# Ten warm-up products instead of six, two more inside the first product stage, and four weight loads that wait for the adapter's first half

## The chip, the cores and the metric

The kernel runs on all 8 cores of one Trainium2 chip. Each core computes one of the eight batch rows on its own, and no core sends anything to another. The metric is the device time in microseconds of the slowest core. Before the change it was 204.92 us (median of 3 runs, 204.58 to 205.55).

## The reference

The reference is a block of two residual steps. Only the start of the first one lies near the change:

```python
h = einsum('bsi,boi->bso', x, weight[adapter_ids])      # adapter: x 128 x 512, one 512 x 512 matrix of 8
q, k, v = h @ wq, h @ wk, h @ wv                        # 32 query heads, 8 key heads of 16
x = x + softmax(causal(q k^T / 4)) v @ wo               # first attention, 128 x 128 for each head
# second: 32 query heads of 128 over 512 cached keys and 128 new ones, in 8 groups of 4 heads
o = paged_attention(rmsnorm_rope(x @ Wq2), rmsnorm_rope(x @ Wk2), x @ Wv2, k_cache, v_cache) @ Wo2
x = x + o @ kernel + bias + low_rank_terms(o)
```

Which adapter is taken (`adapter_ids`) and which pages of the cache are read is data, so both are fetched with indirect loads (gathers) that need row numbers first.

## The kernel before, in words

The kernel writes out the order of every engine by hand, one program for each, and couples them with counting semaphores. A wait on an engine holds up everything behind it on that engine.

**SyncE (SP, lines 263 to 309)** issues the plain loads. Row identities, `xT` (the input, transposed), `smalls` and `consts` go first. Then it waits (line 282) until GpSimd has made `gate_diag`, and issues the first attention's weights `wa` in four pieces of 384 KB, one for each 128 rows of the contraction (line 284). Behind them in the same queue stand `la` (1 MB, line 285), the second attention's weights for group 1 (`w_raw`, 1.5 MB, line 270), `wo1` (1 MB), and the weights for group 0 (1.5 MB). Then SP waits for the four gathers of cached keys `k_raw` and issues `lb` (line 290); then it waits for the first group's queries (line 267) and a norm (line 292) and issues the weights of group 2 (`w_raw` again, line 270).

**GpSimd (POOL, lines 405 to 445)** computes the row numbers, gathers the adapter `lw` in two halves of 512 KB (`ld_lw0`, `ld_lw1`, line 321), makes `gate_diag`, waits for the last piece of `wa` (line 409), gathers `k_raw` (4 x 512 KB), splits the weights of group 1 into a high and a low part, waits until `k_raw` has landed (line 416), and gathers `v_raw` (4 x 512 KB).

**TensorE (PE, lines 1566 to 1599)** starts with `warm_up` (line 1114): six products on the zeros of `v_pairs`, two instructions each, which nobody reads. `cond` (line 1121) multiplies the adapter: chunks 0 and 1 after `ld_lw0`, chunks 2 and 3 after `ld_lw1`, 16 instructions each time. ScalarE copies the result to `hT`. `qkv1` (line 1132) is called for four chunks, each after its piece of `wa`; each starts with the key product on line 1137. `scores1`, `factor_a` (needs `la`), the transposes and ScalarE's exponentials follow (first attention), then `out1T` (needs `wo1`), `proj_first` (needs group 0's weights), `cached_kT(0)` (needs `k_raw`), and the eight groups of the second attention.

**VectorE (DVE, lines 792 to 833)** in the first group does four maxima and scalings, then `split_weight(2, 0)` (line 575, waits for the weights of group 2), then `cached_kT_low(1)` (line 653), which writes `KT_l`. PE waits for `KT_l` in `factor_b_sum` (line 1243) with all of the rest of the program behind it.

The lines of the start, as they stand in SP's and PE's programs:

```python
e.wait_ge(ev("po_gate"), 1)                              # SP, 282
for c in range(C):
    e.dma_start(wa[:, c, :], I["w_qkv1"][:, c, :]).then_inc(ev(f"ld_wa{c}"), 16)
...
for c in range(C):                                       # PE, cond
    e.wait_ge(ev(f"ld_lw{2 * c // C}"), 16)
```

Of the kernel before, what the change touches and what calls it, by code (L numbers as in the profile page):

```python
# [16 lines left out]
C = D // P  # L17
# [8 lines left out]
HALVES = 2  # L26
HH = KV1 // HALVES
STEPS = HALVES * R1
WARM_UPS = 6

LEAD = 3
N_ADAPTERS = 8
# [38 lines left out]
def build_program(nc, I, out):  # L71
    ctx = ExitStack()
    with ctx:
# [6 lines left out]
        def flat(ap):  # L80
            return ap.rearrange("p a b -> p (a b)")
# [95 lines left out]
        def ev(name):  # L177
            if name not in sem_of:
                sem_of[name] = ctx.enter_context(nc.semaphore(name))
            return sem_of[name]  # L180

        def since(e, name, n):
            if n >= 1:
                e.wait_ge(ev(name), n)
# [28 lines left out]
        def pool_lows(g, chunks=C):  # L213

            return C * (g - 1) + chunks
# [47 lines left out]
        def sync_program(e):  # L263
            def load_weight(g):

                if g == 2:
                    e.wait_ge(ev("pe_q_first"), 2)
                if g > 2:
                    e.wait_ge(ev("lo_w"), pool_lows(g - 2))
                e.dma_start(w_raw[g % 2][:, :, :], I["w_qkv2"][g, :, :, :]).then_inc(ev(f"ld_w{g % 2}"), 16)  # L270

            def load_output_weight(g):

                since(e, "pe_wo2", g - 1)
                e.dma_start(wo2_w[g % 2][:, :, :], I["w_o2"][g, :, :, :]).then_inc(ev(f"ld_wo2_{g % 2}"), 16)

            e.dma_start(ids[:, :], I["ids"]).then_inc(ev("ld_ids"), 16)
            e.dma_start(xT[:, :, :], I["x_t"]).then_inc(ev("ld_xT"), 16)
            e.dma_start(smalls[:, :], I["smalls"]).then_inc(ev("ld_smalls"), 16)
            e.dma_start(consts[:, :], I["consts"]).then_inc(ev("ld_consts"), 16)  # L280

            e.wait_ge(ev("po_gate"), 1)
            for c in range(C):
                e.dma_start(wa[:, c, :], I["w_qkv1"][:, c, :]).then_inc(ev(f"ld_wa{c}"), 16)
            e.dma_start(la[:, :, :], I["lora_a"]).then_inc(ev("ld_la"), 16)
            load_weight(1)
            e.dma_start(wo1[:, :, :], I["w_o1"]).then_inc(ev("ld_wo1"), 16)
            load_weight(0)
            e.wait_ge(ev("ld_k"), 16 * C)
            e.dma_start(lb[:, :, :], I["lora_b"]).then_inc(ev("ld_lb"), 16)  # L290

            e.wait_ge(ev("po_nr_x"), 2)
            load_weight(2)
            load_output_weight(0)
            e.dma_start(a_eff[:, :, RANK:], I["a_shared"]).then_inc(ev("ld_ffn"), 16)
            e.dma_start(b_eff[RANK:2 * RANK, :], I["b_shared"]).then_inc(ev("ld_ffn"), 16)
            e.dma_start(b_eff[2 * RANK:, :], I["bias"]).then_inc(ev("ld_ffn"), 16)
            e.wait_ge(ev("pe_factor_b"), 1)
            e.dma_start(kern[:, :, :], I["ffn_kernel"]).then_inc(ev("ld_ffn"), 16)
            for i in range(GROUPS):  # L300
                if i + 3 < GROUPS:
                    load_weight(i + 3)
                if i + 1 < GROUPS:
                    load_output_weight(i + 1)
            for half in range(2):
                cols = slice(D // 2 * half, D // 2 * (half + 1))
                e.wait_ge(ev("dv_y"), half + 1)
                e.dma_start(out[:, cols], y[:, cols]).then_inc(ev("st_y"), 16)
            e.wait_ge(ev("st_y"), 32)
# [785 lines left out]
        def tensor_program(e):  # L1095
# [15 lines left out]
                    last = e.transpose(t[:, P * c:P * (c + 1)], src[:, P * c:P * (c + 1)], ident)  # L1111
                return last

            def warm_up():

                e.wait_ge(ev("dv_zero"), 1)
                zeros = flat(v_pairs[:, :, :])
                for _ in range(WARM_UPS):
                    e.matmul(b7[:, 0:KV1 * 2 * HD1], zeros[:, 0:P], zeros, start=True, stop=True)

            def cond():

                e.wait_ge(ev("ld_xT"), 16)
                for c in range(C):
                    e.wait_ge(ev(f"ld_lw{2 * c // C}"), 16)
                    for o in range(C):
                        last = e.matmul(pair[o // 2][:, o % 2, 0:P], lw[:, c, P * o:P * (o + 1)], xT[:, c, :],
                                        start=(c == 0), stop=(c == C - 1))
                        if c == C - 1 and o % 2 == 1:
                            last.then_inc(ev("pe_hT"), 1)  # L1130
# [411 lines left out]
            def last_group():  # L1542
# [19 lines left out]
                for half in range(2):  # L1562
                    for c in range(KC - 2, KC):
                        pv_last(c, half)

            warm_up()
            cond()
            for c in range(C):
                qkv1(c)
# [30 lines left out]

        block = ctx.enter_context(nc.Block())
        block.sync(sync_program)
        block.gpsimd(pool_program)
        block.vector(vector_program)
        block.scalar(scalar_program)
        block.tensor(tensor_program)

# [65 lines left out]
```

## Time and profile before

| what | value |
|---|---|
| median of the runs | 204.92 us (204.58 to 205.55) |
| time of the profiled execution | 204.62 us |
| span of its slowest core (core 1) | 202.8 us |
| spans of the eight cores | 200.0 to 202.8 us |
| PE, DVE, ACT, POOL busy on core 1 | 95%, 71%, 58%, 53% of the span |

The span runs from the first to the last instruction of a core; the 1.8 us between it and the time of the same execution lie around the program. The eight cores run the same program on different data, so a comparison of their rows shows what a different moment of a landing does to the rest. Shares of busy time are averages over stages with different limits; PE's 95% doesn't say that PE sets the pace at the start. Granted clock 1.00 stands for TensorE's 2.4 GHz, 0.50 for 1.2 GHz.

### The profile page before, as it was taken

Reading aid. Unit: us, or ns where it says so; the run is one execution under the profiler, and the core shown is the slowest. Engines: PE = TensorE matmul, PEld = TensorE weight load, DVE = VectorE, ACT = ScalarE, POOL = GpSimd, SP = SyncE. Lnnn points to the kernel's source line nnn. Section 1 sums busy time; section 2 is a strip of 40 time slices with the busy share of each in tenths; the row PEclk is TensorE's granted clock in tenths of the full one; section 3 lists DMA queues with packets and bytes.
Section 4 is the critical chain, followed back from the end, with each engine's and each line's share of the span. In section 5 each row is a group of like instructions: output and inputs, shape, how many; then the busy total and the mean of one; then the engine's idle time right before and its main releaser. Section 6 shows DMA issues by size and latency. Waiting matters only on the chain.

```text
span 202.8 us, 3574 instructions; the slowest of 8 cores (200.0 to 202.8 us)
## 1 busy us (share of the span) xinstructions
PE 191.7 (95%) x1121; PEld 153.4 (76%) x1121; DVE 144.9 (71%) x386; ACT 117.6 (58%) x351; POOL 108.0 (53%) x129
## 2 busy tenths in 40 slices
PE   7469999999996999999999999999999999999994
PEld 6369544598795697698689869868986986877993
DVE  1720498426987789787998798799879887868441
ACT  2111399606485679557757765775776579474400
POOL 4202563586208683893698189359818935570000
PEclk9879999999999999999999999999999999999999
DMA  5699999569999958144350805535000500500001
GB/s 104 195 288 340 304 346 324 187 212 261 262 289 334 318 221 288 43 191 162 148 204 14 303 11 200 167 145 191 19 0 6 200 0 3 179 29 2 3 0 52
DMA packets 6356, 33.19 MB, mean 164 GB/s; under 512 B 1313, under 2 KB 1825, under 8 KB 3778
## 3 DMA queue, kind: packets, MB, share of 16 engines
q1 hardware_dynamic: 4898, 27.72, 40.9%
q0 software_dynamic: 1440, 5.24, 8.2%
q8 instruction: 9, 0.15, 0.3%
q14 instruction: 9, 0.07, 0.1%
HBM read 32.70 MB, written 0.26 MB: 163 GB/s over the span
## 4 chain that ended last, share of the span: by engine, by line
PE 82%; ACT 6%; DMA 6%; DVE 2%; another core or an unknown queue 1%; POOL 1%; issue 1%; ACTq 0%
PE bank L1411 12%; PE pair L1427 10%; ACT p L865 6%; PE bank L1374 6%; PE pair L1359 5%; PE pair L1355 5%; PE pair L1356 5%; DMA lw<-in_adapters,rows 4%; PE bank L1283 3%; PE bank L1284 3%; PE bank L1287 3%; PE pair L1374 3%; PE bank L1205 2%; PE pair L1455 2%; PE pair L1143 2%; PE bank L1395 2%
## 5 line engine op out<-in xcount | busy, mean ns | idle before, releaser
L365 POOL TENSOR_TENSOR wg_l<-w_raw,wg_h 128x768 fp32r<-128x768 f32 x24 | 43.9, 1863 | 1.8 <-DVE wg_h L575 1.3
L969 ACT ACTIVATE prob<-prob,stats 128x640 f32<-128x640 f32 x32 | 26.6, 832 | 11.6 <-DVE stats L663 11.6
L663 DVE CUSTOM_DVE_ANT_0 prob<-pair,key_mask,stats 128x640 f32<-128x640 f32 x32 | 28.1, 878 | 5.8 <-PE pair L1359 5.8
L392 POOL TENSOR_TENSOR qk<-qk,qk_sin 128x512 f32<-128x512 f32 x7 | 8.9, 1279 | 28.1 <-DVE qk_sin L591 28.0
L1427 PE MATMUL pair<-wo_w,OT 128*128 128x512 f32 x48 | 21.6, 592 | 0.0
L1355 PE MATMUL pair<-KT_h,QT_h 128*128 128x320 f32 x64 | 20.4, 319 | 0.0
L1359 PE MATMUL pair<-KT_h,QT_l 128*128 128x320 f32 x64 | 19.9, 310 | 0.1
L1356 PE MATMUL pair<-KT_l,QT_h 128*128 128x320 f32 x64 | 19.8, 309 | 0.0
L977 ACT ACTIVATE PT_h<-bank 128x512 fp32r<-128x512 f32 x26 | 15.4, 598 | 5.9 <-PE bank L1374 5.9
L402 POOL TENSOR_TENSOR V_l<-v_raw,V_h 128x512 fp32r<-128x512 f32 x8 | 11.7, 1467 | 12.0 <-ACT V_h L957 12.0
L675 DVE TENSOR_SCALAR prob<-prob,stats 128x640 f32<-128x640 f32 (+2 forms) x33 | 17.9, 565 | 0.3
L682 DVE TENSOR_TENSOR PT_l<-bank,PT_h 128x512 fp32r<-128x512 f32 x26 | 17.3, 679 | 1.1 <-ACT PT_h L977 1.1
L1374 PE MATMUL bank<-consts,prob 128*128 128x128 f32 x104 | 15.4, 273 | 0.1
L1427 PEld LDWEIGHTS pair<-wo_w,OT 128*128 128x128 f32 x48 | 8.7, 190 | 8.6 <-issue 8.6
L1374 PEld LDWEIGHTS bank<-consts,prob 128*128 128x128 f32 x104 | 12.4, 140 | 1.6 <-issue 0.3
L865 ACT ACTIVATE p<-p,nm 128x128 f32<-128x128 f32 x32 | 12.3, 387 | 1.8 <-DVE nm L521 1.3
L1411 PE MATMUL bank<-PT_h,V_h 128*128 128x512 f32 x28 | 12.9, 459 | 0.5 <-DVE qk_sin L623 0.5
L1355 PEld LDWEIGHTS pair<-KT_h,QT_h 128*128 128x128 f32 x64 | 12.0, 188 | 1.4 <-issue 0.4
L1356 PEld LDWEIGHTS pair<-KT_l,QT_h 128*128 128x128 f32 x64 | 12.0, 188 | 0.8 <-issue 0.2
L1359 PEld LDWEIGHTS pair<-KT_h,QT_l 128*128 128x128 f32 x64 | 12.0, 188 | 0.4 <-DVE QT_l L637 0.4
L1283 PE MATMUL bank<-wg_h,xT_h 128*128 128x512 f32 x28 | 11.2, 399 | 0.0
L1411 PE MATMUL bank<-PT_l,V_h 128*128 128x512 f32 x28 | 11.1, 396 | 0.0
(227 smaller groups left out, 509.7 us busy)
## 6 DMA issues: line engine op xcount, KB each, us to landing
w_raw<-in_w_qkv SPq DMA_DIRECT2D x8, 1536.0 KB, 8.7
wo_w<-in_w_o SPq DMA_DIRECT2D x8, 1024.0 KB, 5.9
wa<-in_w_qkv SPq DMA_DIRECT2D x4, 384.0 KB, 9.5
la<-in_lora_a SPq DMA_DIRECT2D x1, 1024.0 KB, 12.3
wo<-in_w_o SPq DMA_DIRECT2D x1, 1024.0 KB, 21.0
kern<-in_lora_b SPq DMA_DIRECT2D x1, 1024.0 KB
kern<-in_ffn_kernel SPq DMA_DIRECT2D x1, 1024.0 KB
xT<-in_x_t SPq DMA_DIRECT2D x1, 256.0 KB, 3.2
```

What stands on the lines that cost most here:

```text
L365: e.tensor_tensor(lo, raw, f32(hi), ALU.subtract).then_inc(ev("lo_w"), 1)
L663: e.tensor_tensor_reduce(out=prob[:, h, :].rearrange("p (a k) -> p a k", a=2), in0=pair[h % 2][:, :, 0:KEYS // 2], in1=key_mask[:, :].rear ...
L675: e.tensor_scalar(out=prob[:, h, keys], in0=prob[:, h, keys], scalar1=inv2[:, h:h + 1], scalar2=None, op0=ALU.mult).then_inc(ev("dv_norm"), 1)
L682: e.tensor_tensor(lo, pT2_bank(i, c), f32(hi), ALU.subtract)\
L865: e.activation(p1[n % 3][:, j, :], p1[n % 3][:, j, :], ACT.Exp, bias=nm1[n % 3][:, j:j + 1], scale=-1.0, accum_out=sum1[:, r, h:h + 1]).th ...
L969: e.activation(prob[:, h, :], prob[:, h, :], ACT.Exp, bias=nm2[:, h:h + 1], scale=-1.0, accum_out=sum2[:, h:h + 1]).then_inc(ev("ac_exp2"), 1)
L1355: e.matmul(o, QT_h[:, hc], KT_h[:, ks2], start=True, stop=False)
L1356: e.matmul(o, QT_h[:, hc], KT_l[:, ks2], start=False, stop=False)
L1359: last = e.matmul(o, QT_l[:, hc], KT_h[:, ks2], start=False, stop=True)
L1374: last = e.transpose(t[:, P * h:P * (h + 1)], prob[:, h, P * c:P * (c + 1)], ident)
L1411: last = e.matmul(b5, v, p, start=(c == 0 and m == 0), stop=(c == KC - 1 and m == 2))
L1427: last = e.matmul(wo2_bank(i), OT[:, P * h:P * (h + 1)], wo2_w[i % 2][:, h, :], start=(h == 0), stop=(h == R2 - 1))
```

## The change

PE's warm-up run grows from six products to ten. Two further products on zeros stand in `cond` between chunk 1 and chunk 2, ahead of the wait for the adapter's second half. SP waits for the landing of the adapter's first half, and no longer for `gate_diag`, before it issues the four pieces of `wa` and all that stands behind them. No other instruction changes its place.

```diff
-WARM_UPS = 6
+WARM_UPS = 10
+FILLERS = 2
...
-            e.wait_ge(ev("po_gate"), 1)
+            e.wait_ge(ev("ld_lw0"), 16)
             for c in range(C):
                 e.dma_start(wa[:, c, :], I["w_qkv1"][:, c, :]).then_inc(ev(f"ld_wa{c}"), 16)
...
-            def warm_up():
+            def warm_up(times):
...
-                for _ in range(WARM_UPS):
+                for _ in range(times):
                     e.matmul(b7[:, 0:KV1 * 2 * HD1], zeros[:, 0:P], zeros, start=True, stop=True)
...
                 for c in range(C):
+                    if c == C // 2:
+                        warm_up(FILLERS)
                     e.wait_ge(ev(f"ld_lw{2 * c // C}"), 16)
...
-            warm_up()
+            warm_up(WARM_UPS)
             cond()
```

## Rows read from the trace of the kernel before

**Rows 1.** Spans and mean granted clock of the cores (five of eight).
```profile
core 1: 202.8 us, clock 0.992
...
core 3: 202.1 us, clock 0.976
core 4: 200.0 us, clock 0.991
core 5: 202.0 us, clock 0.991
core 6: 202.4 us, clock 0.983
```

**Rows 2.** Chain of waits, core 1: start us, us, what.
```profile
5.48 8.85 DMA lw<-in_adapters,rows
```

**Rows 3.** Timeline, core 1, 0 to 24: start, us, instruction, count, [idle before <-releaser].
```profile
1.17 5.00 PE L1119 MATMUL bank<-v_pairs 128*128 128x256 f32 x12 [1.17 <-DVE v_pairs L457]
...
6.88 2.15 SPq L284 DMA_DIRECT2D wa<-in_w_qkv  x4
...
9.12 3.57 PE L1127 MATMUL pair<-xT,lw 128*128 128x128 f32 x16 [2.95 <-DMA lw<-in_adapters,rows]
...
14.37 2.05 PE L1127 MATMUL pair<-xT,lw 128*128 128x128 f32 x16 [1.68 <-DMA lw<-in_adapters,rows]
...
19.00 0.98 POOL L321 DMA_INDIRECT k_raw<-in_k_rows,rows  x1 [12.14 <-DMA wa<-in_w_qkv]
...
20.57 0.39 PE L1137 MATMUL bank<-hT,wa 128*128 128x128 f32 x2
```

**Rows 4.** Stretches, core 1: PE, PEld, DVE, ACT, POOL busy, clock, DMA share, GB/s.
```profile
9.00:12.30 3.30, 3.18 (x15) 3.21 (x16) 2.27 (x13) 1.68 (x3) 0.00 (x0) 0.50 0.97 247
```

**Rows 5.** Timeline, core 5, 0 to 24 us.
```profile
7.80 1.98 SPq L284 DMA_DIRECT2D wa<-in_w_qkv  x4
...
8.54 2.02 PE L1127 MATMUL pair<-xT,lw 128*128 128x128 f32 x16 [1.88 <-DMA lw<-in_adapters,rows]
...
10.91 2.05 PE L1127 MATMUL pair<-xT,lw 128*128 128x128 f32 x16 [0.35 <-DMA lw<-in_adapters,rows]
...
16.87 0.98 POOL L321 DMA_INDIRECT k_raw<-in_k_rows,rows  x1 [9.10 <-DMA wa<-in_w_qkv]
...
17.49 0.39 PE L1137 MATMUL bank<-hT,wa 128*128 128x128 f32 x2
```

**Rows 6.** Chain of waits, core 5.
```profile
46.77 12.78 DMA w_raw<-in_w_qkv
```

**Rows 7.** Timeline of SyncE's queue, line 290: core 1, then core 5.
```profile
39.76 0.33 SPq L290 DMA_DIRECT2D kern<-in_lora_b  x1
...
39.77 0.33 SPq L290 DMA_DIRECT2D kern<-in_lora_b  x1
```

**Rows 8.** Timeline of VectorE, 50 to 67 us, line 653: core 5, then core 4.
```profile
60.05 0.68 DVE L653 TENSOR_TENSOR KT_l<-pair,KT_h 128x512 fp32r<-128x512 f32 x1
...
59.50 0.69 DVE L653 TENSOR_TENSOR KT_l<-pair,KT_h 128x512 fp32r<-128x512 f32 x1 [1.84 <-ACT KT_h L937]
```

**Rows 9.** Stretches, core 5 (columns of rows 4).
```profile
60.00:66.00 6.00, 4.62 (x17) 3.32 (x18) 5.17 (x12) 0.60 (x1) 4.77 (x9) 0.72 1.03 329
```

**Rows 10.** Timeline of the start: core 3 (two rows), core 4 (one), core 6 (two).
```profile
9.55 5.44 PE L1127 MATMUL pair<-xT,lw 128*128 128x128 f32 x32 [2.89 <-DMA lw<-in_adapters,rows]
...
19.13 0.39 PE L1137 MATMUL bank<-hT,wa 128*128 128x128 f32 x2
...
18.98 0.39 PE L1137 MATMUL bank<-hT,wa 128*128 128x128 f32 x2
...
8.46 3.41 PE L1127 MATMUL pair<-xT,lw 128*128 128x128 f32 x16 [2.78 <-DMA lw<-in_adapters,rows]
...
21.37 0.39 PE L1137 MATMUL bank<-hT,wa 128*128 128x128 f32 x2
```

**Rows 11.** Stretches, core 3 (columns of rows 4).
```profile
20.00:36.00 16.00, 16.00 (x72) 8.04 (x70) 12.33 (x73) 13.86 (x68) 6.96 (x6) 0.82 1.00 333
```

## The prediction

> **What bounds the kernel now.** I began with the spans of the cores: eight copies of one program end between 200.0 and 202.8 us [rows 1], and the slowest one is the metric. So the question is what makes core 1 slow, and whether the change reaches every other core that is nearly as slow.
>
> The chain of waits of core 1 starts with a transfer: 8.85 us go by between the issue of the adapter's second half and the products on it [rows 2]. The timeline of the start shows the same from the engines' side [rows 3]. PE ends its six products on zeros at 6.17 and stands for 2.95 us, until the first half lands and it starts at 9.12. Its 16 instructions then take 3.57 us, against 2.05 us for the 16 on the second half. The reader should look at the clock beside them: from 9.0 to 12.3 us it was granted 0.50, the 1.2 GHz level, after that standstill [rows 4]. But PE stands again until 14.37, so the slow products cost nothing by themselves here: the second half of the adapter is what comes last. SP had issued the four pieces of weights at 6.88, so they and the adapter were in flight together. The last piece landed when POOL's wait ended, at 19.00; PE came to that chunk at 20.57. Weights have 1.6 us to spare, the adapter none.
>
> Core 5 shows nearly the changed program [rows 5]. By chance its weights were issued at 7.80, only 0.74 us before its first adapter half let PE start (8.54). PE was granted the high clock (16 instructions in 2.02 us), the second half was there 2.37 us after the first (10.91), the last piece landed at 16.87, and PE started its last chunk at 17.49, which is 3.1 us ahead of core 1. And yet core 5 ends at 202.0 [rows 1]. Its chain says why: 12.78 us of waiting for `w_raw`, the weights of group 2, issued at 46.77 and there at 59.55 [rows 6]. Behind them VectorE's queue holds `KT_l`, and PE waits for `KT_l`. So there are two limits, one at 20 us and one at 60 us.
>
> From the last chunk to the end, core 4 needs 200.0 - 18.98 = 181.0 us and core 6 202.4 - 21.37 = 181.0; core 1 needs 182.2, core 3 183.0, core 5 184.5 [rows 1, 3, 5, 10]. Core 3's 2.0 us more go with a granted clock of 0.82 from 20 to 36 us [rows 11]. For core 5, `KT_l` at 60.05 is 141.95 us from its end, where core 4's, at 59.50, is 140.5 from its own [rows 1, 8]: 1.45 us more, with a granted clock of 0.72 from 60 to 66 us after PE had stood waiting [rows 9].
>
> **The change part by part.** *Warm-up.* Four more products are eight instructions. The twelve took 5.00 us [rows 3], so eight take at most 3.3 us at their mean; at the high level, half of that, 1.7 us. PE stands for 2.95 us there, so they cost between nothing and 0.4 us of delay. I take 1.7 and nothing: the first of the twelve ran at the low level and pull the mean up. PE then stands for about 1.2 us; core 5 stood for 1.88 and kept the high clock [rows 5]. So I expect the 16 instructions in 2.05 us and not 3.57.
>
> *Fillers.* Two products are four instructions, by the same rows 0.8 to 1.7 us; I take 0.9. Core 5 had 0.35 us left between its two halves, so about 0.55 us comes on top. `cond` then ends near 9.12 + 2.05 + 0.9 + 2.05 = 14.1 on core 1, against 16.4. The cover of the fillers is the wait for the weights, next; if the weights came early, 0.55 to 1.35 us would be seen.
>
> *The wait on SP.* The weights are issued when the first half lands, on core 1 near 9.1 in place of 6.88, so 2.2 us later. Four more loads behind them on SP's queue (`la`, group 1's weights, `wo1`, group 0's weights) shift as well, and POOL, which waits for the last piece, issues the four `k_raw` gathers later if that piece is later. From issue to last landing the rows give 16.87 - 7.80 = 9.1 us (core 5) and 19.00 - 6.88 = 12.1 us (core 1). I take 9.1: there, as in the changed kernel, little of the adapter was still in flight. The last chunk then starts 9.1 us after the first half: core 1 at 18.2 instead of 20.57 (gain 2.3; by 12.1 it is a loss of 0.65), core 6 at 17.6 instead of 21.37 (gain 3.8), core 3 at 18.65 instead of 19.13 (gain 0.5), core 5 at 17.6, as before [rows 3, 5, 10]. `la` has no row for its landing: its delay costs between nothing and its shift, 2.2 us. I take nothing, since PE comes to it behind the last chunk, which waits for a piece issued ahead of it.
>
> By PE's path alone the cores would end at: core 1 202.8 - 2.3 = 200.5, core 6 202.4 - 3.8 = 198.6, core 3 202.1 - 0.5 = 201.6.
>
> *The load at 60 us.* An earlier start does not bring `w_raw` for group 2 forward by itself. It stands behind `lb`, the `v_raw` gathers and the end of `k_raw`, and with 46.77 as its issue core 5 still waited until 59.55. The end of `k_raw` can move later by nothing, or by up to the 2.2 us of the later issue. I take nothing: core 5's weights were issued 0.92 us after core 1's, and `k_raw` had landed at 39.77 and 39.76 [rows 7]. So a core that is early at 20 us is stopped near 60.05, as core 5 was, and ends near 202.0. I expect one of cores 1, 5 and 6 to be in this case.
>
> *The clock after the change.* Core 3's row has a third level, 0.82 of full, which cost it 183.0 - 181.0 = 2.0 us. The price to the sum, were core 1 to meet it, is from rows: 200.5 + 2.0 = 202.5.
>
> **The sum.** The end is the later of 201.6 (core 3's path) and 202.0 (a core stopped at 60 us): 202.0, which is 0.8 us under 202.8. Against its own execution of 204.62 us that is 203.8 us. The median shown is 204.92, 0.3 above that execution; against it the forecast is 0.55% faster.
>
> **The rivals.** *A, the load at 60 us does not bind.* The weights of group 2 also move forward because their issue does, and the adapter no longer shares its time in flight. For it: core 4 had `KT_l` at 59.50 with no wait for the load. Against it: rows 6. The end is then 200.5 (if the 0.82 clock stays away) to 201.6, the time 202.3 to 203.4.
>
> *B, the gain is not there.* The clock still falls on a core whose first half lands late after the zeros, or the 0.82 level takes more cores, or `la` comes late. For it: core 3's first half comes at 9.55. A low clock in the second half costs 3.57 - 2.05 = 1.5 us on that core. Core 1's path ends at 200.5 + 1.5 = 202.0 with the first, 202.5 with the second, 200.5 + 2.2 = 202.7 with the third; if the last piece takes its 12.1 us again, at 202.8 + 0.65 = 203.45. The time is 203.8 to 205.3.
>
> *C, slower: the later issue reaches the load at 60 us.* The queue holds back the whole stream by the 2.2 us; then `k_raw`, `lb`, `v_raw` and group 2's weights land 2.2 us later, core 5's case ends at 202.0 + 2.2 = 204.2, and the time is 206.0. It decides from the point at which `k_raw` lands over 0.8 us later than now, since 202.0 + 0.8 is core 1's end of today, and makes the kernel measurably slower from some 2.1 us. For it: transfers keep the queues full (247 GB/s at 9 to 12 us and 333 at 20 to 36 [rows 4, 11]), so time lost at the start isn't won back. Against it: rows 7.
>
> **How the numbers follow.** 0.5%, 1.0 us, is about what a measurement of this kernel can tell from no change. The forecast case gets 0.45: a core stopped near 60 us, 203.3 to 204.4, and about half of that is over 0.5% faster (under 203.9). A gets 0.25, all of it faster. B gets 0.20, of it 0.05 for the 0.82 clock on core 1, all but its lowest times within 0.5%, and I count it there. C gets 0.10, which I count as slower in full. That makes 0.48 faster, 0.42 the same, 0.10 slower. The range takes in A nearly to its lower end, 202.4, and B and C up to a shift of 1.6 us in core 5's case (202.0 + 1.6 + 1.8), 205.4; about 1 in 10 is left out on either side.
>
> **What would show it.** Right: on every core PE's gap ahead of `cond` shrinks to about 1 us and the 16 instructions of the first half take about 2.05 us; the issue of the weights follows that half at once; the last chunk starts near 18 us on cores 1 and 6; the chain of the slowest core names `w_raw` and line 575 near 60 us. Wrong: 3.57 us in `cond`, SP's line 290 over 1 us later than 39.8, a last chunk after 20 us, or a slowest core with no wait at 60 us.

## The result, and the profile after

The changed kernel takes 207.93 us (median, 207.17 to 210.35) beside 205.24 us (204.58 to 206.69) of the kernel before on the same chip: the ratio is 1.0116, 95% interval 1.0062 to 1.0170. It is slower by about 1.2%, where 0.55% faster was forecast, and it lies above the range. The ratio, here and below, leaves disturbed runs out. The profiled execution took 207.53 us; its slowest core is core 3, with a span of 205.7 us.

Spans and mean granted clock of four cores after the change, beside [rows 1]:

```profile
core 1: 204.3 us, clock 0.991
...
core 3: 205.7 us, clock 0.983
...
core 5: 198.4 us, clock 1.000
core 6: 202.6 us, clock 0.991
```

Core 5 is earlier than any core was before, and core 3 later than any. On the mean of the eight cores the span is 202.1 us, against 201.65 before: 0.5 us (with the 0.82 clock of [rows 11] in the figure of before). The slowest core grew by 2.9 us. So the loss is first of all one of the late cores.

The timeline of the start, core 1, then core 3, then core 5, beside [rows 3, 5, 10]. The changed lines have moved down a little: the products on zeros are L1120, `cond` L1130, the key product L1140, SP's weights L285, POOL's gathers L322:

```profile
1.18 7.04 PE L1120 MATMUL bank<-v_pairs 128*128 128x256 f32 x20 [1.18 <-DVE v_pairs L458]
...
9.97 1.85 SPq L285 DMA_DIRECT2D wa<-in_w_qkv  x4
...
10.09 2.02 PE L1130 MATMUL pair<-xT,lw 128*128 128x128 f32 x16 [1.88 <-DMA lw<-in_adapters,rows]
...
11.95 1.03 PE L1120 MATMUL bank<-v_pairs 128*128 128x256 f32 x4
...
15.36 0.46 PE L1140 MATMUL bank<-hT,wa 128*128 128x128 f32 x2 [0.59 <-DMA wa<-in_w_qkv]
...
19.83 0.46 PE L1140 MATMUL bank<-hT,wa 128*128 128x128 f32 x2
19.95 0.98 POOL L322 DMA_INDIRECT k_raw<-in_k_rows,rows  x1 [12.89 <-DMA wa<-in_w_qkv]
...
10.70 1.75 SPq L285 DMA_DIRECT2D wa<-in_w_qkv  x4
...
10.81 3.24 PE L1130 MATMUL pair<-xT,lw 128*128 128x128 f32 x16 [3.41 <-DMA lw<-in_adapters,rows]
...
20.84 0.98 POOL L322 DMA_INDIRECT k_raw<-in_k_rows,rows  x1 [13.71 <-DMA wa<-in_w_qkv]
...
21.27 0.39 PE L1140 MATMUL bank<-hT,wa 128*128 128x128 f32 x2
...
8.42 2.29 SPq L285 DMA_DIRECT2D wa<-in_w_qkv  x4
...
17.36 0.39 PE L1140 MATMUL bank<-hT,wa 128*128 128x128 f32 x2
```

On core 1 the standstill ahead of `cond` is 1.88 us instead of 2.95, the 16 instructions take 2.02 us instead of 3.57, and after the fillers (1.03 us) nothing is waited for until the first piece of weights (0.59 us). The second half of the adapter is no longer what comes last. But the first half came at 10.09, not at 9.12, the weights went out at 9.97, and the last chunk starts at 19.83: 0.74 us ahead of before. On core 3 all of this is late: first half 10.81, low clock, last chunk 21.27 against 19.13.

Bytes that moved on core 3, by stretches (columns of rows 4; the last two are DMA share and GB/s), after the change:

```profile
4.00:10.00 6.00, 3.41 (x15) 2.63 (x13) 3.33 (x15) 0.85 (x3) 2.42 (x3) 1.00 0.84 178
10.00:14.00 4.00, 3.19 (x17) 3.22 (x18) 1.39 (x10) 0.84 (x1) 0.00 (x0) 0.67 0.71 159
14.00:20.00 6.00, 5.97 (x46) 5.55 (x45) 0.00 (x0) 0.77 (x2) 0.00 (x0) 0.93 0.94 259
20.00:38.00 18.00, 17.91 (x105) 10.30 (x106) 12.85 (x75) 14.73 (x70) 9.46 (x9) 1.00 1.00 326
```

The same stretches of core 3 before the change:

```profile
4.00:10.00 6.00, 3.11 (x11) 2.06 (x10) 2.71 (x13) 0.22 (x2) 2.51 (x3) 1.00 0.88 221
10.00:14.00 4.00, 4.00 (x24) 4.00 (x23) 1.93 (x12) 1.47 (x3) 0.00 (x0) 0.57 1.00 248
14.00:20.00 6.00, 5.97 (x53) 5.78 (x53) 0.44 (x1) 0.77 (x2) 2.06 (x3) 1.00 1.01 346
20.00:38.00 18.00, 18.00 (x90) 9.62 (x90) 12.86 (x75) 15.11 (x71) 8.26 (x8) 0.84 0.98 330
```

This is where the loss is made. From 4 to 20 us the queues moved 6 x 43 + 4 x 89 + 6 x 87 = 1,136 KB less than before. From 20 to 38 us they are full in both kernels, at 326 and 330 GB/s: a stream that is short of bytes there has no room to catch up. 1,136 KB at 326 GB/s are 3.5 us. Core 3 is the worst case: on the mean of the eight cores the queues moved 4.41 MB from 4 to 20 us before the change and 3.71 MB after it (the GB/s of that stretch, times 16 us). The 0.7 MB between them are about 2.1 us at 326 GB/s.

SyncE's queue in the timeline: the issue of `lb`, which follows the landing of `k_raw`, beside [rows 7]. Core 1, then core 3, and last core 3 of the kernel before:

```profile
41.81 0.33 SPq L291 DMA_DIRECT2D kern<-in_lora_b  x1
...
42.94 0.33 SPq L291 DMA_DIRECT2D kern<-in_lora_b  x1
...
38.73 0.33 SPq L290 DMA_DIRECT2D kern<-in_lora_b  x1
```

Core 1 was at 39.76 and is at 41.81; core 3 was at 38.73 and is 4.2 us later. On the mean of the eight cores the issue of the weights moved from 7.06 to 9.88 (2.8 us) and `k_raw` from 39.28 to 41.64 (2.4 us).

The chain of waits, core 1, then core 3, beside [rows 2, 6]:

```profile
49.80 11.95 DMA w_raw<-in_w_qkv
...
46.86 15.57 DMA v_raw<-in_v_rows,rows
```

What is late here is not the issue of group 2's weights but the bytes ahead of them: core 1 issued them 1.27 us earlier than before (49.80, before 51.07), and VectorE could start on them 1.15 us later (61.77, before 60.62).

The timeline of core 3 near 60 us, beside [rows 8]:

```profile
62.45 0.63 ACT L958 ACTIVATE V_h<-v_raw 128x512 fp32r<-128x512 f32 x1 [1.81 <-DMA v_raw<-in_v_rows,rows]
62.65 0.56 DVE L576 CAST wg_h<-w_raw 128x768 fp32r<-128x768 f32 x1 [2.55 <-DMA w_raw<-in_w_qkv]
...
63.60 0.69 DVE L654 TENSOR_TENSOR KT_l<-pair,KT_h 128x512 fp32r<-128x512 f32 x1 [0.39 <-ACT KT_h L938]
...
64.44 0.59 PE L1247 MATMUL pair<-x,consts 128*32 128x256 f32 x2 [2.26 <-DVE KT_l L654]
```

The loads of group 2 and of the cached values now end the chain: VectorE stands for 2.55 us for `w_raw`, ScalarE for 1.81 us for `v_raw`, and PE for 2.26 us for `KT_l`. Before the change the wait ahead of the split of group 2's weights was over 1 us on core 5 alone [rows 6]; now it is so on five cores. PE's standstill is followed by the low clock, as on core 5 before [rows 9]: stretches of core 3, columns of rows 4.

```profile
62.00:72.00 10.00, 7.23 (x30) 4.93 (x29) 7.52 (x14) 5.18 (x11) 6.41 (x11) 0.83 0.98 336
```

`KT_l` at 63.60 is 142.1 us from the end of core 3; on the cores without such a stretch it is 140.5 us. How much of core 3's end comes from 60 us can be estimated from the rows. From the last chunk to `KT_l` it takes 40.5 us where no load holds it up (cores 4, 6 and 7 before, core 5 after), and core 3 took 42.3. So about 1.8 us come from the late loads and 1.6 us from the clock behind them; without both core 3 would have ended near 202.3, under the 202.8 of before, so its late start alone would not have made the kernel slower.

### The profile page after: what moved, and what is told of

Its sections match the earlier page's. It is cut to its first block, busy times and chain, and to the rows that moved or that the text cites. A ratio compares the mean times of both kernels' runs of the same rounds, so it can differ in the third digit from the quotient of the medians.

```text
span 205.7 us, 3598 instructions; the slowest of 8 cores (198.4 to 205.7 us)
## 1 busy us (share of the span) xinstructions
PE 195.0 (95%) x1133; PEld 156.5 (76%) x1133; DVE 144.7 (70%) x386; ACT 117.5 (57%) x351; POOL 107.9 (52%) x129
## 4 chain that ended last, share of the span: by engine, by line
PE 74%; DMA 12%; ACT 5%; POOL 4%; DVE 2%; issue 1%; ACTq 0%
PE bank L1414 12%; PE pair L1430 10%; DMA v_raw<-in_v_rows,rows 8%; PE bank L1377 6%; ACT p L866 5%; PE pair L1362 4%; PE pair L1358 4%; PE pair L1359 4%; DMA lw<-in_adapters,rows 3%; PE pair L1377 3%; PE bank L1286 3%; PE bank L1287 3%; PE bank L1290 3%; PE pair L1130 2%; PE pair L1458 2%; POOL wg_l L360 2%
## 5 line engine op out<-in xcount | busy, mean ns | idle before, releaser
L1377 PE MATMUL bank<-consts,prob 128*128 128x128 f32 x104 | 16.2, 282 | 0.1
L1377 PEld LDWEIGHTS bank<-consts,prob 128*128 128x128 f32 x104 | 13.2, 147 | 2.0 <-issue 0.7
L1414 PE MATMUL bank<-PT_l,V_h 128*128 128x512 f32 x28 | 11.6, 413 | 0.0
L1414 PE MATMUL bank<-PT_h,V_l 128*128 128x512 f32 x28 | 11.4, 408 | 0.0
```

What stands on the lines that cost most here:

```text
L1377: last = e.transpose(t[:, P * h:P * (h + 1)], prob[:, h, P * c:P * (c + 1)], ident)
L1414: last = e.matmul(b5, v, p, start=(c == 0 and m == 0), stop=(c == KC - 1 and m == 2))
```

## The experiments

Ratios are against the kernel before, timed beside each kernel on the same chip. The figures of the table are means over the eight cores of one profile each, in us, except "waiting" (cores on which VectorE stood over 1 us ahead of the split of group 2's weights) and "latest `KT_l`" (the core on which it starts last). From `KT_l` to the end it is 140.5 us in every one of these kernels, and 1.2 to 2.4 us more on a core whose clock fell there.

| kernel | weights issued | last chunk | `k_raw` landed | waiting | latest `KT_l` | ratio (95%) |
|---|---|---|---|---|---|---|
| before | 7.06 | 19.50 | 39.28 | 1 | 62.32 | 1 |
| change | 9.88 | 19.89 | 41.64 | 5 | 63.60 | 1.0116 (1.0062 to 1.0170) |
| e1, zeros alone | 7.35 | 18.93 | 39.97 | 4 | 61.73 | 1.0034 (1.0003 to 1.0065) |
| e2, wait alone | 9.51 | 19.64 | 41.15 | 4 | 63.86 | 1.0127 (1.0075 to 1.0180) |
| e6, wait for the second half | 11.38 | 20.83 | 42.97 | 7 | 64.54 | 1.0225 (1.0181 to 1.0269) |
| e5, `la` ahead of the wait | 9.30 | 21.84 | 39.90 | 1 | 64.40 | 1.0114 (1.0067 to 1.0161) |
| e13, change, half of `la` | 8.91 | 18.49 | 38.32 | 1 | 60.70 | 0.9972 (0.9936 to 1.0008) |
| e14, zeros, half of `la` | 7.04 | 18.13 | 37.08 | 0 | 60.79 | 0.9959 (0.9923 to 0.9996) |
| e15, before, 768 KB more | 6.91 | 19.12 | 41.74 | 6 | 62.87 | 1.0120 (1.0086 to 1.0155) |

One profile is one draw, so it helps that four kernels further down (e3, e4, e7 and e8) differ from the change, from before or from the zeros alone only near 60 us: they repeat the start and the stream. Without the wait (before, e4, e1, e8) the weights go out at 7.1 to 7.7 us on the mean, and `k_raw` has landed at 39.28, 39.94, 39.97 and 40.34. With it (change, e3, e7, e2) they go out at 9.4 to 9.9, and `k_raw` has landed at 41.64, 41.49, 41.93 and 41.15. The shift is clear of the spread, but on these means it is 1.7 us and not 2.4. The last chunk starts at 19.50 and 19.69 with the start of before, and at 19.89, 19.17 and 19.84 with the changed one: no gain, and no loss that the spread would not cover.

**The two parts apart.** Zeros alone (e1): the change, but SP waits as before.

```diff
-            e.wait_ge(ev("ld_lw0"), 16)
+            e.wait_ge(ev("po_gate"), 1)
```

> Ten warm-up products and the two fillers, but SyncE waits for gate_diag again, as before the change. Theory (the later issue of the weights delays the whole stream of loads): k_raw has landed near 39.3 us on the mean core (38.4 to 39.9 before, 41.6 after), the first half of cond takes about 2.05 us at the high clock on most cores, and the time is 0 to 1% under the kernel before. Rival (the products on zeros cost the time, by holding PE or by another clock later): the time is about 1% above the kernel before, as after the change, with k_raw still near 39.3.

The wait alone (e2): the kernel before, six warm-ups and no fillers, with the wait of the change.

```diff
-            e.wait_ge(ev("po_gate"), 1)
+            e.wait_ge(ev("ld_lw0"), 16)
```

> Only SyncE's wait for the adapter's first half; six warm-up products and no fillers, as before the change. Theory (the later issue delays the stream): k_raw lands near 41.6 us, VectorE waits 1 to 3 us for group 2's weights (line 575 of the kernel before) on most cores, and the time is 1 to 1.5% above the kernel before. Rival (zeros): the time is within 0.5% of the kernel before.

Core 1 of e2, the timeline of SP, VectorE and PE:

```profile
9.52 1.98 SPq L284 DMA_DIRECT2D wa<-in_w_qkv  x4
...
42.05 0.33 SPq L290 DMA_DIRECT2D kern<-in_lora_b  x1
...
62.48 0.56 DVE L575 CAST wg_h<-w_raw 128x768 fp32r<-128x768 f32 x1 [3.38 <-DMA w_raw<-in_w_qkv]
...
64.69 0.69 PE L1244 MATMUL pair<-x,consts 128*32 128x256 f32 x2 [3.51 <-DVE KT_l L653]
```

The wait alone costs 1.27%, all that the change costs; the same waits stand in its slowest core. The zeros alone brought the last chunk forward by 0.6 us on the mean and still gained nothing: 1.0034 (1.0003 to 1.0065), where up to 1% under before had been expected. On four cores VectorE then stood 1.2 to 3.2 us for group 2's weights; e14, below, has the same zeros without that wait.

**The wait doubled (e6).** SP waits for the second half of the adapter.

```diff
-            e.wait_ge(ev("ld_lw0"), 16)
+            e.wait_ge(ev("ld_lw1"), 16)
```

> The changed kernel, but SyncE waits for the adapter's second half instead of the first, so the weights are issued another 1 to 2 us later (near 11.5 us). Theory (each us of later issue moves the end of k_raw and the loads behind it by 0.8 to 1 us): k_raw lands near 43 us on the mean core, group 2's weights hold VectorE for 3 us or more, and the time is another 0.5 to 1% above the changed kernel, 2% above the kernel before. Rival (the adapter in flight alone gives back what the later issue takes): k_raw stays near 41.6 and the time within 0.3% of the changed kernel.

Core 3 of e6, SP's queue and VectorE:

```profile
11.88 1.75 SPq L285 DMA_DIRECT2D wa<-in_w_qkv  x4
...
43.39 0.33 SPq L291 DMA_DIRECT2D kern<-in_lora_b  x1
...
63.42 0.56 DVE L576 CAST wg_h<-w_raw 128x768 fp32r<-128x768 f32 x1 [2.96 <-DMA w_raw<-in_w_qkv]
```

1.5 us more on the issue of the weights are 1.3 us more on `k_raw` and another 1.1% of time. The last chunk is later as well, by 0.9 us, so e6 alone doesn't say which of the two costs the time.

**The queue kept busy (e5).** `la` goes out first, so that the queue has 1 MB to move during the wait.

```diff
+            e.wait_ge(ev("po_gate"), 1)
+            e.dma_start(la[:, :, :], I["lora_a"]).then_inc(ev("ld_la"), 16)
             e.wait_ge(ev("ld_lw0"), 16)
...
-            e.dma_start(la[:, :, :], I["lora_a"]).then_inc(ev("ld_la"), 16)
```

> The changed kernel, with the 1 MB load la issued once gate_diag is there (near 7 us) and ahead of the wait for the adapter's first half; the four pieces of weights and the rest behind the wait as in the change. Theory (what hurts is that the transfer queues run dry near 9 to 11 us, so that the same bytes end later): k_raw has landed near 40 us again on the mean core (39.3 before, 41.6 after), though the last piece of weights lands as late as after the change or later (19.4 us or more). Rival (k_raw is late because its gathers are issued only when the last piece of weights has landed): k_raw lands at 41.6 us or later, with the last piece. The time lies between the kernel before and the changed kernel by the theory, 0 to 1% above before, and 1% or more above it by the rival.

Core 4 of e5, its slowest: SP, POOL and PE.

```profile
7.94 0.33 SPq L284 DMA_DIRECT2D la<-in_lora_a  x1
8.57 2.77 SPq L287 DMA_DIRECT2D wa<-in_w_qkv  x4
...
21.20 0.97 POOL L323 DMA_INDIRECT k_raw<-in_k_rows,rows  x1 [13.29 <-DMA wa<-in_w_qkv]
...
23.86 0.39 PE L1141 MATMUL bank<-hT,wa 128*128 128x128 f32 x2
...
41.12 0.33 SPq L292 DMA_DIRECT2D kern<-in_lora_b  x1
```

`k_raw` was back at 39.90 on the mean though the gathers for it were issued later than in the change (21.20 on core 4), and 4.30 MB had moved from 4 to 20 us on the mean (3.71 in the change, 4.41 before). So its delay comes from bytes not moved, not from the later issue of the gathers. The wait at 60 us was gone but for one core. The time was not, against the 0 to 1% that was expected: now the weights themselves came late (12.6 us from issue to the last piece on core 4, where PE stood 3.95 us for the first piece and then ran the first chunks at a granted clock of 0.50), and the last chunk started at 21.84 on the mean. From there to `KT_l` core 4 took 40.5 us, so nothing was lost near 60 us. The loss had moved to the start.

**What carries the loss: start or stream?** e5 left that open, since the change delays both. e13 keeps the program of the changed start and takes 512 KB out of the stream: it loads half of `la` and multiplies that half twice, so its low-rank term is not the reference's. e14 does the same without the wait.

```diff
-            e.dma_start(la[:, :, :], I["lora_a"]).then_inc(ev("ld_la"), 16)
+            e.dma_start(la[:, 0:C // 2, :], I["lora_a"][:, 0:C // 2, :]).then_inc(ev("ld_la"), 16)
...
-                    last = e.matmul(b1[RANK * m:RANK * (m + 1), :], gate_diag[:, m, :], la[:, m, :], start=True, stop=True)
+                    last = e.matmul(b1[RANK * m:RANK * (m + 1), :], gate_diag[:, m, :], la[:, m % 2, :], start=True, stop=True)
```

> The change with half of la left out: 512 KB of its 1 MB are loaded, and the products on la use chunks 0 and 1 twice, so the low-rank term is not the reference's. The start stays as in the change (the weights are still issued when the first half has landed, near 9.9 us; the last chunk near 19.9 on the mean). Theory (the loss is the whole stream's delay, paid near 60 us): 512 KB at the 326 GB/s of 20 to 38 us are 1.6 us, so k_raw lands on the mean near 40.0 in place of 41.64, as in the zeros alone, and the ratio to before is 1.000 to 1.006 in place of 1.0116. Rival (the loss is made at the start, where the weights come later than before): k_raw lands earlier just the same, but the ratio stays at 1.009 to 1.013.

> The control: zeros alone (the wait for gate_diag as before) with the same half of la left out, and the same change to the low-rank term. k_raw near 38.4 in place of 39.97. Theory: the load near 60 us binds some cores in the zeros alone too (idle ahead of the split 1.21 us on the mean), so 0.992 to 1.000 in place of 1.0034. Rival: as the zeros alone, 1.001 to 1.006.

e15 keeps the start of before and puts 768 KB into the stream:

```diff
             e.dma_start(la[:, :, :], I["lora_a"]).then_inc(ev("ld_la"), 16)
+            e.dma_start(kern[:, 0:3, :], I["lora_b"][:, 0:3, :]).then_inc(ev("ld_more"), 16)
...
+            e.wait_ge(ev("ld_more"), 16)
             e.wait_ge(ev("ld_k"), 16 * C)
             e.dma_start(lb[:, :, :], I["lora_b"]).then_inc(ev("ld_lb"), 16)
```

> The kernel before with 768 KB more in SP's queue, behind la and ahead of group 1's weights: a copy of three quarters of lb into lb's own place, which is loaded again in full later. Nothing of it is needed early; wa and the products at the start stand ahead of it. 768 KB at 326 GB/s are 2.4 us, what the change cost k_raw on the mean. Theory: k_raw lands near 41.7, and the kernel before becomes slower by what the change costs, 1.009 to 1.015, with the wait ahead of the split of group 2's weights on most cores. Rival (the start): the last chunk stays near 19.5 and the ratio is 0.998 to 1.004.

Core 3 of e13, SP, PE, SP and VectorE:

```profile
9.89 1.97 SPq L285 DMA_DIRECT2D wa<-in_w_qkv  x4
...
19.17 0.39 PE L1140 MATMUL bank<-hT,wa 128*128 128x128 f32 x2
...
39.86 0.33 SPq L291 DMA_DIRECT2D kern<-in_lora_b  x1
...
57.63 0.56 DVE L576 CAST wg_h<-w_raw 128x768 fp32r<-128x768 f32 x1 [0.24 <-DMA w_raw<-in_w_qkv]
```

Core 3 of e15, the same four:

```profile
7.51 1.75 SPq L284 DMA_DIRECT2D wa<-in_w_qkv  x4
...
19.25 0.39 PE L1139 MATMUL bank<-hT,wa 128*128 128x128 f32 x2
...
41.51 0.33 SPq L292 DMA_DIRECT2D kern<-in_lora_b  x1
...
61.24 0.56 DVE L577 CAST wg_h<-w_raw 128x768 fp32r<-128x768 f32 x1 [3.37 <-DMA w_raw<-in_w_qkv]
```

Core 3 of e13 has its weights at 9.89, as late as the mean core of the change, and stands 0.24 us at the split. Core 3 of e15 has them at 7.51, a last chunk as early as in e13, and stands 3.37 us. The times follow the stream: 0.9972 with the late weights, 1.0120 with the early ones. With 512 KB gone the wait costs 0.9972 against 0.9959, which the intervals don't tell apart; with the whole stream it is 1.0116 against 1.0034. `k_raw` in e13 landed 1.7 us earlier than expected (38.32, not 40.0); the first half of the adapter came at 9.03 in that profile against 10.00 in the change's, so about 1 us of it may be the start's and not the missing load's. The last chunk was 1.4 us earlier than the change's too, and the ratio lies under the 1.000 to 1.006 expected. So e13 alone doesn't part start and stream. e15 does: its start is that of before, and its time is lost between the last chunk and `KT_l`, where core 6, its slowest, took 44.3 us in place of 40.5.

**The order at 60 us (e3, e4): no answer.** To let `KT_l` go ahead of the late weights, VectorE's split was moved behind the last low part of the probabilities, ahead of `scale_k(1)`, in the change (e3) and in before (e4).

```diff
-                split_weight(2, 0)
                 cached_kT_low(1)
...
+                split_weight(2, 0)
                 scale_k(1)
```

> The changed kernel, with VectorE's first split of group 2's weights moved from ahead of KT_l to behind the fourth PT_l of the first group, just ahead of the scaling of the new key; nothing else. Theory (the late loads hurt because KT_l, and with it PE, stands behind them near 60 us): KT_l no longer waits for w_raw, PE's idle time there falls from 2.2 us to about 1.1 us, the clock stays high from 60 to 70 us, and the time falls by 1 to 2.5 us against the changed kernel (207.5 to about 205.5 or less). Rival (the loss lies in the start and not at 60 us): the time stays within 0.5 us of the changed kernel. v_raw, which lands at about the same time and stands ahead of KT_h on ScalarE, may take over the wait: then part of the gain is missing on the slowest core.

> The kernel before, with the same move of VectorE's first split of group 2's weights. Theory: only a core that is early at 20 us was stopped by w_raw before the change (one of eight in the profile, by 2 us and a low clock), so the slowest core gains little: 0 to 0.4% under the kernel before. Rival (the wait at 60 us sets the end of most executions before the change too): 0.5% or more under it.

1.0339 and 1.0261. VectorE no longer stood for `w_raw`, but `KT_l` to the end grew from 140.5 to 146.1 us in both: the split also feeds POOL's low part and what waits for that (on core 3 of e4 POOL stood 5.29 us for the split, and PE then 4.36 us for POOL). A gain had been expected, of 1 to 2.5 us on the change and of up to 0.4% on before. The move costs more than the wait that it goes around, so these two say little about the wait itself, and I don't count them.

**The clock at 60 us (e7, e8).** Two products on resident data, behind `x1_back()` in `first_group`, fill PE's standstill there, in the change (e7) and in the zeros alone (e8).

```diff
+                for _ in range(2):
+                    e.matmul(b1[:, 0:2 * P], ident, consts[:, 0:2 * P], start=True, stop=True)
```

> The changed kernel, with two more products nobody reads (128 x 256, on the identity and the causal mask, into a free bank) between the transposes of x1 and the wait for KT_l in the first group, near 60 us. Theory (part of the loss on the slowest cores is the low clock behind PE's standstill there, 1.5 us for each low stretch): the granted clock stays at 1.00 from 60 to 72 us on cores that stood for about 2.3 us, KT_l to the end is 140.5 us on all cores, and the time falls by 0.3 to 0.8% against the changed kernel. Rival (the loss is the late loads alone): the time is within 0.2% of the changed kernel.

> The ten warm-up products and two fillers without SyncE's new wait, and the two products near 60 us. Theory (the products on zeros make the mean core about 0.9 us earlier, and the slowest core loses it again at 60 us through the late loads and the low clock): without the low clock the slowest core ends near 202 us of span, 0.3 to 0.8% under the kernel before. Rival (the slowest core is stopped by the late loads themselves): within 0.3% of the kernel before, or above it.

1.0139 (1.0092 to 1.0185) and 1.0012 (0.9976 to 1.0048): no gain on 1.0116 and 1.0034 that the intervals show, where 0.3 to 0.8% under the change, and under before, had been expected. The low stretch was left on one core in e7 and on none in e8, but the latest `KT_l` of e7 was at 64.87. The clock adds to the loss on the cores that it meets (core 7, the slowest of e7, was one), but the loss is there without it: core 0 of e9, below, ends at 206.0 with 140.6 us behind `KT_l`.

**`lb` earlier (e9, e10, e11), and `v_raw` too (e12).** `lb` no longer waits for `k_raw`: in the change, in the zeros alone, in before. In e12, zeros alone, POOL's gathers of `v_raw` don't wait either (the second edit, in e12 alone).

```diff
-            e.wait_ge(ev("ld_k"), 16 * C)
             e.dma_start(lb[:, :, :], I["lora_b"]).then_inc(ev("ld_lb"), 16)
...
-            e.wait_ge(ev("ld_k"), 16 * C)
             gather_values(range(C))
```

> The changed kernel, with the 1 MB load lb issued behind group 0's weights at once, without SyncE's wait for k_raw. Theory (the end is set near 60 us by v_raw and group 2's weights, which stand behind lb and a dry stretch of 2 to 3 us around the landing of k_raw): those two land 2 to 3 us earlier, VectorE's wait for group 2's weights falls from 1.8 us on the mean core to under 0.5, and the time falls by 0.7 to 1.5% against the changed kernel, to about the kernel before or 0.4% under it. Rival (lb shares the queues with k_raw and pushes it back, so that the same bytes end at the same time): k_raw lands 1 us or more later and the time stays within 0.4% of the changed kernel.

> Ten warm-up products and two fillers, SyncE's wait as before the change (for gate_diag), and lb without its wait for k_raw. Theory: the 0.9 us that the zeros gain on the mean core is no longer lost at 60 us; the slowest core ends at 201 to 202 us of span, and the time is 0.7 to 1.3% under the kernel before, better than both. Rival: within 0.4% of the kernel before, as with the zeros alone.

> The kernel before, with lb issued without its wait for k_raw; nothing else. Theory: in the kernel before PE's path sets the end on seven of eight cores, so this gains little: 0 to 0.4%. If it gains as much as with the zeros, then the 60 us stop set the end before the change as well, and the zeros gain nothing.

> As the kernel with zeros and the early lb, and GpSimd gathers v_raw without its wait for k_raw. Theory: v_raw is issued when GpSimd has done its splits, near 40 us, which was at most 0.3 to 1 us behind k_raw, so within 0.3% of that kernel; better only where k_raw lands after 40.5 us.

1.0118 (1.0068 to 1.0168), 1.0025 (0.9989 to 1.0061), 1.0012 (0.9977 to 1.0047) and 0.9971 (0.9933 to 1.0009). Expected were 0.7 to 1.5% under the change for e9 and 0.7 to 1.3% under before for e10; neither came. `lb` ahead only pushes `k_raw` back: in e9 the gathers of `v_raw`, which wait for it, went out at 45.70 on the mean instead of 42.09, and VectorE stood over 1 us on seven cores. The stream is one line: what is let in front delays the rest. e12 is the quickest of the kernels that load everything, but its interval takes in 1; a gain on before is not shown.

## Why the prediction was wrong

*Warm-up and fillers:* as forecast where the first half came soon. The four products cost 7.04 - 5.00 = 2.04 us on core 1 (1.7 taken), the fillers 1.03 (0.9 taken), and `cond` took 2.02 us in its first half on five of eight cores. On cores 3, 6 and 7 PE stood 2.8 to 3.4 us and the clock fell all the same: the first of rival B's cases. It cost core 3 at most the 0.43 us by which PE came to the last chunk (21.27) behind the last piece of weights (20.84), and core 7 at most 2.1 us (20.86, 18.74); core 7 ended at 201.9.

*The wait on SP:* the 9.1 us from issue to last piece came out at 9.5 on the mean (9.98 on core 1, 10.14 on core 3, 7.97 on core 5), a little over what was taken. The moment it counts from was off by more: 9.1 for core 1, measured 9.97, because the first half landed later. So the gain of 2.3 us at the last chunk of core 1 became 0.74, and on the mean of the cores the last chunk came 0.4 us later than before, which is within the spread of the repeats above. *`la`:* nothing taken, and nothing seen on core 1, where PE goes from its scores to the products on `la` (23.13) without a wait.

*The load at 60 us:* this is the step that failed. "The end of `k_raw` can move later by nothing, or by up to the 2.2 us of the later issue. I take nothing" measured 2.4 us on the mean, 1.7 us over the repeats. One core was expected to be stopped at 60 us, and five were. The two rows that it rested on [rows 7] were of two cores with issues 0.92 us apart and first halves 0.58 us apart the other way: core 5's adapter came early, and in spite of its late issue its queues had moved more by 20 us, 4.45 MB from 4 us on against core 1's 4.25. So its late issue had cost no bytes, and the rows could not show what a costly one does. In the change core 5 is early again (weights at 8.42, `k_raw` at 39.16) and loses nothing; on the other cores the first half lands at 9.3 us and later, the weights behind it, and bytes are lost that full queues cannot make up. e6 (more delay, more loss), e13 beside e14 (bytes out, the wait's cost no longer seen) and e15 (bytes in, loss there) show it. The prediction had the better evidence in hand, in rival C's own "for it": queues that stay full from 20 to 36 us.

*Rival C* is what happened, and its sum held with larger terms. Against core 5's case of before, core 3 issued its weights 2.90 us later (10.70, 7.80), `k_raw` landed 3.17 later (42.94, 39.77), the split started 3.08 later (62.65, 59.57), `KT_l` 3.55 later (63.60, 60.05; ScalarE's `KT_h` stood behind the late `v_raw` and adds 0.39), and the end came 3.7 later. The split of core 5 before:

```profile
59.57 0.56 DVE L575 CAST wg_h<-w_raw 128x768 fp32r<-128x768 f32 x1 [3.87 <-DMA w_raw<-in_w_qkv]
```

C had reckoned with 2.2 and a span of 204.2; it was 205.7. Its point of decision, 0.8 us on `k_raw`, was passed two to three times over. Only the core was another than C had in mind: core 5, early again, ended at 198.4, and the cores that were stopped had their first half at 9.3 us or later.

*The sum* set 203.8, worked out from the execution of 204.62, against the median of 204.92. So 0.3 of the 1.1 us forecast were the difference between those two, and the gain that the prediction argued for was 0.8 us, 0.4%.

*Rival A* needed the stream to move forward with the adapter out of its way. e13 is what that looks like: a wait of over 1 us at the split on one core (1.02), latest `KT_l` 60.70, but only with 512 KB fewer to load. *The clock:* cores 2 and 3 ran at 0.81 from about 21 to 35 us in the profile of before, and cores 0 and 1 of the same die at 1.00. No core of the other profiles shows that level. The 2.0 us that core 3's path carried for it were no lasting term. What the Trainium skill, "TensorE: Matmul & The Clock Gate", Part 1, says of a whole die does not agree with that one profile, and the others can't test it.

What stays open: what makes the adapter's first half land at 9.0 us on the mean in one profile and at 10.0 in another, while its issue moves by 0.2 us (3.39 and 3.61). PE starts on it at 9.11 to 9.83 us in four profiles with the start of before (before, e4, e11, e15) and at 9.04 to 10.00 in five with the changed one (change, e3, e7, e9, e13). The ranges overlap, so it is not shown that the change delays it.

## What to carry to other kernels

A wait ahead of a load holds back everything behind it on the queue, and if the queues are full later on, most of the delay comes back at the loads at the end of the stream, tens of microseconds away (here 0.8 us for each us). Before a load is delayed, add up what stands behind it and find the first wait in the program that ends on any of it. Two rows that agree are evidence for "no shift" only if the cause that would shift them was at work in one of them.

## What the runs showed of the hardware

The stream gives back little of a late start: over the change, e2 and e6 the weights' issue moved by 2.8, 2.5 and 4.3 us, and `k_raw`, 30 us later, by 2.4, 1.9 and 3.7. From 14 to 20 us core 3 moved 259 GB/s at a DMA share of 0.94 after the change and 346 at 1.01 before: the share alone does not show the missing bytes. In the profile after the change PE's granted clock fell from 1.00 to 0.50 during the adapter's products on the three cores that had stood for 2.78, 2.94 and 3.41 us between the zeros and the adapter, and stayed at 1.00 on the five that had stood for 0.61 to 2.41 us; four more products on zeros did not keep it up on the first three.
